# Decoder layer with two attentions and routed experts: tile 0 is turned inside the last output product, and its first layer goes ahead of the last rows

## What was changed

TensorE turns gathered tile 0 in the middle of the last output product of the last group, and does the first layer of tile 0 before it turns the last group's first half of rows. What it does for the last group's router moves one place later each time. ScalarE takes tiles 0 and 1 ahead of the first half's high rows. VectorE reads the gates of tiles 0 and 1 earlier. GpSimd issues the gather of tile 2 ahead of the first half's power. Two of the four loads of the second layer's weights wait until gathers have landed. The routing and the counts of the last group move one tile step later. `keep_warm` is only moved in the file.

```diff
-CHOOSE, NEW_COUNTS, NEW_LANES = 3, 6, 8
+CHOOSE, NEW_COUNTS, NEW_LANES = 4, 7, 9
...
             for i in range(4):
+                if i >= 2:
+                    sp.wait_ge(gathered[i - 1], 16)
                 sp.dma_start(down[:, 2 * i:2 * i + 2], split[:, 2 * i:2 * i + 2]).then_inc(split_in, 16)
...
             gather(0)
             gather(1)
+            gather(2)
             power(3, G - 1, HALVES[0])
-            gather(2)
             power(3, G, HALVES[1])
             for t in range(SLOTS, TILES):
...
             act.wait_ge(row_out, 16 * (G - 1) + 16)
-            last_high(0)
             take(0)
             take(1)
-            last_turned(0)
+            last_high(0)
             for t in range(TILES + 1):
                 if t > 0:
                     silu(t - 1)
-                if t == 0:
-                    last_high(1)
                 if t + 2 < TILES:
                     take(t + 2)
                 if t == 0:
+                    last_turned(0)
+                    last_high(1)
+                if t == 1:
                     last_hidden(0)
-                if t == 1:
+                if t == 2:
                     last_turned(1)
-                if t == 2:
+                if t == 3:
                     last_hidden(1)
...
                     normed(3, G - 1, x2, HALVES[0])
+                    take(0)
                     rows_low_half(0)
...
             back(G - 1, False)
+            take(1)
             norm(3, G, x2, HALVES[1])
             dve.sem_inc(y_free, 1)
             last_turned(0)
-            take(0)
-            take(1)
             normed(3, G, x2, HALVES[1])
...
-                if t == 0:
+                if t == 1:
                     last_hidden(0)
-                if t == 1:
+                if t == 2:
                     last_turned(1)
-                if t == 2:
+                if t == 3:
                     last_hidden(1)
...
+                            if not more and (b, h) == (GB - 1, H // 2 - 1):
+                                pe.wait_ge(sc_free[0], SC[0] * g + 5)
+                                turn(0)
                         last.then_inc(op_full, 1)
...
-            def last_hidden(h):
+            def last_hidden(h, then=None):
...
                         .then_inc(ov_full, 1)
+                    if then is not None:
+                        addresses(then, 2 * m)
+                        addresses(then, 2 * m + 1)
...
-            pe.wait_ge(sc_free[0], SC[0] * (G - 1) + 5)
-            turn(0)
             turn(1)
             pe.wait_ge(packed_done, 1)
             load(0)
             words = [experts()]
-            last_rows(0)
...
-                if t < LAG and then is not None:
+                if t in (0, LAG - 1):
                     for m in range(MC):
                         addresses(then, m)
                 if t == LAG:
+                    pe.wait_ge(tpA_free, TPA * G + 2)
+                    pe.wait_ge(tpB_free, TPB * G + 2)
                     pe.wait_ge(split_in, 64)
...
                 if t + 2 < TILES:
                     turn(t + 2)
                 if t == 0:
-                    last_hidden(0)
+                    last_rows(0)
                 if t == 1:
+                    last_hidden(0, then)
+                if t == 2:
                     last_rows(1)
-                if t == 2:
+                if t == 3:
                     last_hidden(1)
-                if t == 3:
+                if t == 4:
                     last_logits()
```

More of the change, by code:

```diff
@@ L1558, in turn_first, with keep_warm @@
                 last.then_inc(full, 1)
+            def keep_warm(bank_, count):
+                for _ in range(count):
+                    pe.matmul(bank_[:], still[:, 0:P], still[:], start=True, stop=True, skip_group_check=True)
             def turn_tokens(g):
@@ L1843, in back @@
                                 table(JO, FULL, 1, JO // 8, RANK_OLD)
+                            if not more and (b, h) == (GB - 1, H // 2 - 1):
+                                pe.wait_ge(sc_free[0], SC[0] * g + 5)
+                                turn(0)
                         last.then_inc(op_full, 1)
-            def keep_warm(bank_, count):
-                for _ in range(count):
-                    pe.matmul(bank_[:], still[:, 0:P], still[:], start=True, stop=True, skip_group_check=True)
             pe.wait_ge(still_set, 1)
```

## The computation

```python
def _L0_ffn_ref(x, rw1, rb1, rw2, rb2, ew1, eb1, ew2, eb2):
    b, f, d = x.shape
    t = x.reshape(b * f, d)
    logits = jax.nn.silu(t @ rw1 + rb1) @ rw2 + rb2
    vals, idx = jax.lax.top_k(logits, K)
    rows = jnp.arange(t.shape[0])[:, None]
    masked = jnp.full_like(logits, -jnp.inf).at[rows, idx].set(vals)
    w = jax.nn.softmax(masked, axis=1)
    eh = jax.nn.silu(jnp.einsum('td,edh->teh', t, ew1) + eb1[None])
    eo = jnp.einsum('teh,ehd->ted', eh, ew2) + eb2[None]
    y = t + jnp.einsum('te,ted->td', w, eo)
    return y.reshape(b, f, d)
x = x + _L0_attn_ref(_layernorm(x, axis=-1), L0_attn_w_q, L0_attn_w_k, L0_attn_w_v)
x = x + _L0_xattn_ref(_layernorm(x, axis=-1), ctx_1024, ctx_1024, ...)
x = x + _L0_ffn_ref(_layernorm(x, axis=-1), ...)
```

## The kernel as it stood

| | before |
|---|---|
| median of the timed runs | 474.76 us (474.75 to 474.89) |
| the profiled execution's own time | 475.04 us |
| its span in the profile | 473.2 us |
| TensorE busy | 442.4 us, 93% of the span |
| VectorE busy | 343.9 us, 73% |
| ScalarE busy | 278.1 us, 59% |
| GpSimd busy | 166.3 us, 35% |
| mean granted TensorE clock | 0.98 |
| share of the chain that ended last | TensorE 71%, VectorE 13%, issue 5%, DMA 4% |

### Its profile

How to read it: one execution, slowest core, us unless ns; L and a number is a source line. 1 busy time by engine, 2 the same in 40 slices (tenths; PEclk the granted TensorE clock), 3 DMA queues, 4 the chain that set the end, 5 groups by cost and what they waited for, 6 DMA issues and landing times.

```text
span 473.2 us, 12262 instructions
## 1 busy us (share of the span) xinstructions
PE 442.4 (93%) x4204; PEld 303.4 (64%) x4204; DVE 343.9 (73%) x863; ACT 278.1 (59%) x719; POOL 166.3 (35%) x169
## 2 busy tenths in 40 slices
PE   8899999999999999999999999797999999999970
PEld 3454568665467956556876545686866787888840
DVE  5765667796866887776779688998488875555476
ACT  3565566356547616656634764663766777787730
POOL 1320233040034031023304002233446877777540
PEclk9999999999999999999999999998899999999995
DMA  8921000416210043440041521645113247222656
GB/s 307 349 87 46 1 1 3 133 47 211 100 47 0 0 133 98 168 136 2 1 126 53 179 78 62 254 179 215 47 57 119 79 147 272 72 83 83 189 188 254
DMA packets 20433, 54.51 MB, mean 115 GB/s; under 512 B 3381, under 2 KB 9790, under 8 KB 19616
## 3 DMA queue, kind: packets, MB, share of 16 engines
q1 hardware_dynamic: 16352, 43.34, 26.0%
q0 software_dynamic: 3744, 9.47, 6.8%
q10 hardware_dynamic: 288, 1.05, 0.6%
HBM read 37.00 MB, written 17.76 MB: 116 GB/s over the span
## 4 chain that ended last, share of the span: by engine, by line
PE 71%; DVE 13%; issue 5%; DMA 4%; ACT 2%; POOL 2%; SPq 1%; DVEq 1%; ACTq 0%; POOLq 0%
PE pj L1546 13%; PE pair L1546 12%; PE op L1840 8%; PE tpA L1942 3%; PE pair L1942 3%; PE op L1932 3%; DMA picked<-wch,dst_row 2%; PE pair L1932 2%; PE pj L1932 2%; PE pj L1812 2%; PE sc L1932 2%; PE sc L1735 2%; DMA bias<-in_xbias 2%; PE sc L1775 2%; PE sc L1546 2%
## 5 line engine op out<-in xcount | busy, mean ns | idle before, releaser
L726 ACT ACTIVATE p<-sc,nm 128x128 f32<-128x128 f32 (+1 forms) x128 | 42.0, 342 | 35.9 <-DVE nm L1368 35.6
L1546 PE MATMUL pj<-up,up_f 128*128 128x512 f16 x240 | 58.4, 379 | 3.6 <-DVE rope L992 2.3
L1546 PE MATMUL pair<-up,up_f 128*128 128x512 f16 x240 | 58.3, 379 | 0.5 <-DVE down L1372 0.5
L519 POOL DMA_INDIRECT cst<-rows,src_row x39 | 48.7, 1249 | 21.6 <-issue 8.4
L530 POOL DMA_INDIRECT picked<-wch,dst_row x39 | 40.6, 1042 | 24.5 <-DVE wch L1314 9.3
L1546 PEld LDWEIGHTS pj<-up,up_f 128*128 128x128 f16 x240 | 22.5, 98 | 31.7 <-DVE rope L992 3.8
L1546 PEld LDWEIGHTS pair<-up,up_f 128*128 128x128 f16 x240 | 23.2, 98 | 28.3 <-DVE rope L992 1.5
L462 POOL TENSOR_TENSOR rstd<-veps,nhalf 128x4 f32<-128x4 f32 (+1 forms) x14 | 13.2, 941 | 79.5 <-DVE veps L829 79.0
L1840 PE MATMUL op<-wch,outs 128*128 128x256 f16 x240 | 40.3, 273 | 0.0
L1840 PE MATMUL op<-wcl,outs 128*128 128x256 f16 x120 | 32.7, 273 | 0.0
L1368 DVE TENSOR_REDUCE nm<-sc 128x4 f32<-128x512 f32 (+1 forms) x32 | 17.8, 555 | 20.0 <-PE sc L1775 10.4
(11 more groups left out here) (298 smaller groups left out, 1122.1 us busy)
## 6 DMA issues: line engine op xcount, KB each, us to landing
raws<-in_staged SPq DMA_DIRECT2D x12, 512.0 KB, 5.5
split<-halved SPq DMA_DIRECT2D x12, 512.0 KB, 3.4
down<-split SPq DMA_DIRECT2D x4, 1024.0 KB
rows<-row SPq DMA_DIRECT2D x4, 528.0 KB, 3.1
up<-in_ctx SPq DMA_DIRECT2D x4, 512.0 KB, 5.7
v<-in_w SPq DMA_DIRECT2D x2, 1024.0 KB, 10.4
resid<-outs SPq DMA_DIRECT2D x4, 512.0 KB
up<-split SPq DMA_DIRECT2D x1, 2048.0 KB, 9.7
```

Of the source, the lines that this page charges most:

```text
L519: pool.indirect_dma_start(got[s], None, rows[0:known * L], bass.IndirectOffsetOnAxis(src_row[:, t:t + 1], 0), bounds_check=known * L - 1, ...
L726: last = act.activation((p2[:, 0], p2h)[s][:, i, :], logit(s)[:, i, :], ACT.Exp, bias=nm2[:, s, i:i + 1], scale=1.0, accum_out=sum2[:, s, ...
L1546: last = pe.matmul(out, w(c), v(c), start=(i == 0), stop=(i == len(terms) - 1))
```

## Expected

TensorE was taken to bound the expert stage: about 0.2 us saved, 1.9 to 3 us lost to a second clock fall, up to 1 us given back by routing. Sum: about 1.6 us slower, 476.4 us, range 473.2 to 478.4.

## On the chip

The kernel now needs 0.82% more time.

| | before | after |
|---|---|---|
| median | 474.75 us (474.52 to 474.89, 4 runs) | 479.03 us (477.27 to 479.74, 4 runs) |
| span of the profiled execution | 473.2 us | 475.4 us |
| its own time | 475.04 us | 477.27 us |
| mean granted TensorE clock | 0.980 | 0.988 |

The ratio is 1.0082 (95% interval 1.0058 to 1.0106): slower by 0.8%, about 4 us, above the range of the prediction. The profiled execution is the fastest of the four. The trace therefore shows about half of the loss (2.2 us of 4.3 us), and the rest lies between executions of one kernel.

A forecast was written before the change was run, and what follows sets the result against it.

The forecast's parts named there:

- The direction, and that TensorE would wait for tile 3: TensorE's turn of tile 3 waits for its gather, near 335.5 us; slower by over 0.2%, chance 0.50.
- the prediction was left with 0.2 us: At tile 3's turn, 1.6 us earlier, the first hidden product (1.3 to 1.5 us) is still open, leaving about 0.2 us.
- the forecast loss: Work at half clock on TensorE around the turn of tile 3, costing 1.9 to 3 us.
- How long TensorE would idle: Ahead of the turn of tile 3, TensorE idles some 5 us, twice the earlier gap.
- A second fall of the clock: After TensorE's idling ahead of tile 3's turn, 4 to 6 us of work at half speed, costing 1.9 to 3 us.
- The later routing steps fit into the gathers' slack and may give back up to 1 us.: The last group's routing, moved later, fits into slack of the gathers and returns up to 1 us.
- the predicted sum of 1.6 us slower: Whole kernel: about 1.6 us slower, 476.4 us, range 473.2 to 478.4.
- The rival, that 2 to 3 us of the old gap stay saved: Tile 3's gather lands before TensorE long idles, clock holds, 2 to 3 us saved: 472.3 us; faster by over 0.2%, 0.31.

## Review

### Why the prediction was wrong in its size, and what the slowdown is made of

**The main cause.** The early first layer is followed by two new or longer waits: TensorE waits 2.96 us for the gathered rows of tile 3, and VectorE waits 4.49 us for a tanh of the last group's router. Moving forward what each of them waits for takes away the whole slowdown. With the gather of tile 3 issued earlier on GpSimd, and the last group's second hidden product and its tanh put ahead of tile 0's second layer on TensorE and of the take of tile 5 on ScalarE, the changed kernel goes from a ratio of 1.0082 to the kernel before (1.0058 to 1.0106) to 0.9984 (0.9970 to 0.9999). That is 4.7 us (0.0098 of 475 us). Alone, the gather's move gives 1.0050 (1.0030 to 1.0069) and the other 1.0027 (1.0006 to 1.0049). The first interval overlaps that of the changed kernel, so the share of each is less sure than the sum.

**The direction, and that TensorE would wait for tile 3: right.** The prediction said that the turn of tile 3 would wait for a gather that stands behind the second half's power in GpSimd's order, and come near 335.5 us. It came at 335.50 us, 2.96 us late, released by that gather, which started at 332.48 us. Tile 2's first layer then came 0.72 us earlier than before, where the prediction was left with 0.2 us. The direction is in part luck: the forecast loss was all slow clock, and the profiled execution, at a clock of 1.00, still had a span 2.2 us longer than before. The Trainium skill, page DMA: Bandwidth & Descriptors, section Anatomy of one DMA, puts a DMA from GpSimd at about 2.0 us plus its bytes at 436 GB/s. The estimate for the 135 KB of one tile by that page is 2.3 us. The trace has 2.97 us from the start of the instruction to the release of TensorE for this gather, and the measured figure decides.

**How long TensorE would idle: too long.** The prediction had about 5 us, from first layers at full speed ending near 330.5 us. Tile 0's first layer took 2.31 us at a granted clock of 1.00, where that of tile 1 took 1.50, and 1.24 us of "issue" followed it. From its start to the next turn it was 3.54 us, against 3.18 us before at a clock of 0.50 (2.77 us of matmuls and 0.41 us of "issue"), so the full clock won nothing there. TensorE came to the wait at about 332.5 us and idled 2.96 us.

**A second fall of the clock: right in kind, not in every execution.** In the changed kernel's profiled execution, the fastest of four, the clock stayed at 1.00. With the same wait of 2.9 to 3.0 us, two other kernels show it at 0.63 and 0.52, and at 0.72 and 0.50, in 334 to 338 us. Ten matmuls of zeros in that wait brought the ratio to 1.0042 (1.0021 to 1.0063). That is about 1.9 us of the 3.9 us lost, near the predicted 1.9 to 3 us, but the interval overlaps that of the changed kernel, so that size is not sure. One and the same wait costs clock in some executions and not in others: 2.96 us of waiting once left 1.00 and once 0.63, in kernels whose code is the same up to there. The Trainium skill, page TensorE: Matmul & The Clock Gate, Part 1, section What's actually happening, calls the number of matmuls that a kernel does at the lower clock at its start "run-variable". The traces show the like for a fall in the middle of a kernel. That these falls are what separates 477.27 from 479.74 us is not shown. The mean granted clocks of the four executions are 0.988 at 477.27 us, 0.983 at 478.47 us, 0.986 at 479.59 us and 0.980 at 479.74 us, so they do not simply follow the times.

**The step that failed: "The later routing steps fit into the gathers' slack and may give back up to 1 us."** The step had only the slack of the gathers in it, and not the order of VectorE and ScalarE. In place of a gain, the later second hidden product alone cost about 2.6 us (0.55% of 475 us). The second hidden product moved behind tile 0's second layer and its tanh behind the take of tile 5, so VectorE stood 4.49 us waiting for the tanh (2.06 us before), with the weighing of tile 0 and the low half of tile 2 behind it in its order. That low half came at 349.58 us against 348.77 before, although tile 2's first layer had begun 0.72 us earlier. With this product and its tanh moved forward and nothing else, the ratio fell by 0.55%, to 1.0027 (1.0006 to 1.0049). With a cost of 2.6 us in place of the gain of about 0.5 us, the predicted sum of 1.6 us slower becomes about 4.7 us, against 4.3 us measured. In the traces tiles 4 to 7 took 11.66 us in the changed kernel, 10.01 us before and 10.45 us with this move.

**The counts one step later: a cost, too, not a gain.** The step from tile 12 to 13 grew from 2.97 to 4.03 us while the one before it hardly shrank (3.78 against 3.89 us). That step alone grew by 1.1 us, but others shrank: from tile 7 to tile 13 it is 21.78 us against 21.25 us, 0.5 us more. It can't be undone by itself: with the counts and lanes one step back and the routing left late, the ratio stayed at 1.0082 (1.0056 to 1.0108). There another step grew to 5.55 us, with a new wait of TensorE of 1.61 us and a fall of the clock behind it.

**The rival, that 2 to 3 us of the old gap stay saved: wrong.** With the gather of tile 3 ahead, and the router's second half, its routing and its counts back at the steps of before, the ratio was 0.9997 (0.9982 to 1.0012), with a lead of 0.6 us from tile 4 on that was 0.3 us at the last tile. TensorE then waits 2.2 us for VectorE's copy of the turned rows. How much of the 3 us by which tile 0's first layer starts earlier could be kept by another order of work on ScalarE and VectorE was not tried.

### What to carry to other kernels

When an engine is let start earlier, follow its queue to the first item whose input still comes at the old time: the saved idle time turns up there again, and may cost the clock a second time. Check the in-order queue that produces this input (here a gather behind a power that waits for something unrelated), and move that producer forward in the same change. A small item moved one place later on one engine holds all that stands behind it on the engines that wait for it, so look at what follows the wait in their order, and not only at the item's own slack.

### What the runs showed of the hardware that was not expected

- A gap of TensorE of 1.24 us was followed by a granted clock of 0.54 in one kernel (first layer 2.73 us), and by 1.00 in the six others that had the same gap (first layer 1.50 us). Ahead of that gap TensorE had done tile 0's first layer at the slower pace of 2.30 us, behind another wait of 0.5 us. What made the difference is not shown.
- The 24 matmuls of tile 0's first layer take their weight addresses from a register that is loaded just ahead of them. They took 2.31 us at a clock of 1.00 (2.29 to 2.33 us in all seven kernels with the change), against 1.50 us for the other first layers at that clock, and the next turn came 1.24 us later with no other engine to wait for. Before the change the same layer ran at the lower clock and took 2.77 us, with 0.41 us of such time behind it. That this is the time TensorE needs to work out the addresses is only argued from the word "issue" in the rows.
